# Expert rows scaled by their shares in the expert stage, attention gathers without a bounds check, both pair additions on VectorE, and another order of GpSimd work in the fill

### What does this kernel compute?

```python
h = tok(x, value)                       # embedding rows and values, both layer-normed
h = h + mingru(layernorm(h))            # gates, candidates, scan along the length
h = h + moe(layernorm(h))
h = h + attention(layernorm(h))         # 8 heads, k and v from the other half of the batch
h = h + last(layernorm(h))              # adds only the layer norm here

def moe(xf):                            # 16000 rows, 64 experts of 256 slots, top 2
    scores = sigmoid(xf @ gate_w.T)
    top_scores, top_idx = top_k(scores, 2)
    top_scores = top_scores / (top_scores.sum(-1) + 1e-20) * 2.5
    pos = running count of the row's expert          # its slot; a slot >= 256 is dropped
    buf[expert, pos] = xf row
    y = (silu(buf @ w1) * (buf @ w3)) @ w2           # per expert
    y_pairs = y[expert, pos], 0 where dropped
    return silu(xf @ sw1) * (xf @ sw3) @ sw2 + (y_pairs * top_scores).sum(over the 2)
```

### What was edited?

The four columns behind each row of x3 and x_rows now carry the two scores and the two expert numbers, so the gather of the expert stage brings them with each slot's row. VectorE works out each slot's share from them, and ScalarE multiplies it in as it moves y_ps to y. A dropped slot now points to an added row of zeros in y_slots. The attention gathers lose their bounds check, the setup block loses its share arithmetic, GpSimd no longer touches the pairs, and in the first four steps GpSimd splits q and k ahead of its gathers.

```diff
+ROW = D + 4
-            "x_rows": nc.dram_tensor("x_rows", (B * L, D), ...
-            "y_slots": nc.dram_tensor("y_slots", (SLOTS, D), ...
+            "x_rows": nc.dram_tensor("x_rows", (B * L, ROW), ...
+            "y_slots": nc.dram_tensor("y_slots", (SLOTS + 1, D), ...
...
@@ front, sync
-                if s := it(6):
-                    sp.wait_ge(x3_ready, s.b + 1)
+                if s := it(7):
+                    sp.wait_ge(masked, s.b + 1)
+                    sp.wait_ge(scores_set, s.b + 1)
                     sp.dma_start(dram["x_rows"]..., x3[:, s.q4, :, :]).then_inc(rows_stored[s.q4], 16)
@@ front, end of vector
-            dve.tensor_tensor(keep["slots"][:, :, :], slot_0[:, :, :], late[:, :, :], ALU.add)
+            known = n.done(dve.tensor_tensor(slot_0[:, :, :], slot_0[:, :, :], late[:, :, :], ALU.add))
+            dve.wait_ge(dve_done, known)
+            cut = n.done(dve.tensor_scalar(slot_0[:, :, :], slot_0[:, :, :], float(SLOTS), None, ALU.min))
+            dve.wait_ge(dve_done, cut)
+            dve.tensor_copy(keep["slots"][:, :, :], slot_0[:, :, :])
@@ experts, scalar
-                    act.copy(y[:, s.q2, :, :].rearrange("p (e u) d -> p e (u d)", e=2),
-                             y_ps[:, :, :2 * D]).then_inc(y_copied, 1)
+                    act.wait_ge(shares_ready, s.b + 1)
+                    for u in range(4):
+                        last = act.activation(y[:, s.q2, u, :], y_ps[:, u // 2, u % 2 * D:(u % 2 + 1) * D], ACT.Copy,
+                                              scale=share[:, s.q2, u:u + 1])
+                    last.then_inc(y_copied, 1)
@@ experts, vector
+            def shares(s):
+                dve.wait_ge(x_there[s.q4], s.b4 * 64 + 64)
+                if s.after(2):
+                    dve.wait_ge(y_copied, s.b - 1)
+                a, b = xs[:, s.q4, :, D], xs[:, s.q4, :, D + 1]
+                mine = own[:, 2 * s.b:2 * s.b + 2, :].rearrange("p e u -> p (e u)")
+                n.done(dve.tensor_tensor(first[:, 0, :], xs[:, s.q4, :, D + 2], mine, ALU.is_equal))
+                n.done(dve.tensor_tensor(first[:, 1, :], a, b, ALU.subtract))
+                both = n.done(dve.scalar_tensor_tensor(out=total[:, 0, :], in0=a, scalar=1e-20, in1=b, op0=ALU.add, op1=ALU.add))
+                dve.wait_ge(share_step, both)
+                n.done(dve.reciprocal(total[:, 1, :], total[:, 0, :]))
+                chosen = n.done(dve.tensor_tensor(first[:, 0, :], first[:, 0, :], first[:, 1, :], ALU.mult))
+                dve.wait_ge(share_step, chosen)
+                score = n.done(dve.tensor_tensor(first[:, 1, :], first[:, 0, :], b, ALU.add))
+                dve.wait_ge(share_step, score)
+                dve.scalar_tensor_tensor(out=share[:, s.q2, :], in0=first[:, 1, :], scalar=2.5, in1=total[:, 1, :],
+                                         op0=ALU.mult, op1=ALU.mult).then_inc(shares_ready, 1)
...
                     dve.tensor_tensor(e_hid[:, s.q2, :], e_hid[:, s.q2, :], hid_ps[:, CAP:], ALU.mult).then_inc(e_hid_ready, 1)
+                    shares(s)
                 if s := it(4):
                     dve.wait_ge(shared_down, s.b + 1)
@@ attention, setup block
-                pool.memset(y[:, :, :, :], 0.0).then_inc(pool_done, 1)
-                pool.memset(v[:, :, :, :, :], 1.0).then_inc(pool_done, 1)
...
-                sp.wait_ge(ones_there, 16)
...
-                (seven dependent VectorE operations: slots to int32, the shares of all rows)
+                n.done(dve.memset(v[:, :, :, :, :], 1.0))
@@ attention, gpsimd
-                        in_offset=bass.IndirectOffsetOnAxis(ap=slots_i[...], axis=0),
-                        bounds_check=SLOTS - 1, oob_is_err=False,
+                        in_offset=bass.IndirectOffsetOnAxis(ap=slots[...], axis=0),
...
-                if s := it(0):
-                    gather(s, 0, 5)
-                if s := it(1):
-                    add_second(s, scale_second(s))
-                if s := it(3):
-                    split_rest(s, 0, q_rest)
-                ...
+                filling = it.i < 4
+                if filling:
+                    if projected:
+                        split_rest(projected, 0, q_rest)
+                        split_rest(projected, 1, k_rest)
+                    gather(gathered, 0, 4)
+                    if summed:
+                        root(summed, var4_ready, 0, rstd4_ready, x4_ready)
+                    gather(gathered, 4, 2 * C)
+                else:
+                    (the order of before, without the pairs)
@@ attention, vector
-                  (t = 1 and 2: four scalar_tensor_tensor of 125x128, h += share * first pair)
+            def add_pairs(s):
+                dve.wait_ge(y_there[s.q2], s.b2 * 128 + 128)
+                here = h[:, bass.ds(tile(s), C), :]
+                one = n.done(dve.tensor_tensor(here, here, pair_rows(s, 0), ALU.add))
+                dve.wait_ge(vec_done, one)
+                dve.tensor_tensor(here, here, pair_rows(s, 1), ALU.add).then_inc(pairs_added, 1)
...
-                        if t == 6:
-                            dve.wait_ge(combined, done(summed))
-                            stats_of(summed, 0, (0, 1))
-                        if t == 8:
+                        if t == 8:
+                            add_pairs(summed)
+                            stats_of(summed, 0, (0, 1))
+                        if t == 10:
                             taken = stats_of(summed, 0, (2, 3))
                             moments_of(summed, 0, taken)
```

More of the change, by code:

```diff
@@ L112, in build @@
             "w_t": sb("w_t", [128, 6, 128]),
-            "top_scores": sb("top_scores", [T, NT, 2]),
-            "slots": sb("slots", [T, NT, 2]),
+            "slots": sb("slots", [T, NT, 2], I32),
             "who": sb("who", [128, E * 2], I32),
@@ L117, in build @@
         dram = {
-            "x_rows": nc.dram_tensor("x_rows", (B * L, D), F32, kind="Internal").ap(),
-            "y_slots": nc.dram_tensor("y_slots", (SLOTS, D), F32, kind="Internal").ap(),
+            "x_rows": nc.dram_tensor("x_rows", (B * L, ROW), F32, kind="Internal").ap(),
+            "y_slots": nc.dram_tensor("y_slots", (SLOTS + 1, D), F32, kind="Internal").ap(),
             "x_t": nc.dram_tensor("x_t", (B, D, L), F32, kind="Internal").ap(),
@@ L177, in front @@
         scan = sb("scan", [D, 2, L])
-        x3 = sb("x3", [T, 4, C, D])
+        x3 = sb("x3", [T, 4, C, ROW])
         x3_t = sb("x3_t", [D, 2, L])
@@ L187, in front @@
         tagged = sb("tagged", [T, 2, C, 2, 2, E], BF16)
-        expert = sb("expert", [T, 2, C, 2])
         hot = sb("hot", [T, 2, C, 2, E], BF16)
@@ L227, in front @@
         masked = sem("masked")
+        scores_set = sem("scores_set")
         rank_ready = sem("rank_ready")
@@ L327, in scores @@
                 act.wait_ge(top_ready, s.b + 1)
[L328 to L329 removed]
+                act.activation(x3[:, s.q4, :, D:D + 2], top8[:, s.q2, :, 0:2], ACT.Sigmoid).then_inc(scores_set, 1)
             def copy_x3t(s):
@@ L398, in body @@
                         act.wait_ge(rows_stored[s.q4], s.b4 * 16)
-                    norm(now, 2, x3[:, s.q4, :, :], h_rows(s), x3_ready)
+                    norm(now, 2, x3[:, s.q4, :, :D], h_rows(s), x3_ready)
                 if s := it(4):
@@ L456, in transpose_x3 @@
                 for c in range(C):
-                    last = pe.transpose(x3t_ps[:, c * T:(c + 1) * T], x3[:, s.q4, c, :], ident[:T, :T])
+                    last = pe.transpose(x3t_ps[:, c * T:(c + 1) * T], x3[:, s.q4, c, :D], ident[:T, :T])
                 last.then_inc(x3t_ready, 1)
@@ L587, in experts_as_floats @@
                 dve.wait_ge(dve_done, found)
-                return n.done(dve.tensor_copy(expert[:, s.q2, :, :], top_i[:, s.tile():s.tile() + C, 0:2]))
+                return n.done(dve.tensor_copy(x3[:, s.q4, :, D + 2:], top_i[:, s.tile():s.tile() + C, 0:2]))
             def route(s, known):
@@ L596, in route @@
                 lit = n.done(dve.tensor_tensor(
-                    hot[:, s.q2, :, :, :].rearrange("p c k e -> p (c k) e"),
-                    bc(expert_no[:, :], 1, 2 * C, [T, 2 * C, E]),
-                    bc(expert[:, s.q2, :, :].rearrange("p c k -> p (c k)"), 2, E, [T, 2 * C, E]), ALU.is_equal))
+                    hot[:, s.q2, :, :, :], expert_no[:, :].unsqueeze(1).unsqueeze(2).to_broadcast([T, C, 2, E]),
+                    bc(x3[:, s.q4, :, D + 2:], 3, E, [T, C, 2, E]), ALU.is_equal))
                 dve.wait_ge(dve_done, lit)
@@ L858, in experts @@
         xt = sb("xt", [D, 4, L])
-        xs = sb("xs", [128, 4, 4, D])
+        xs = sb("xs", [128, 4, 4, ROW])
+        own = sb("own", [128, E, 2])
+        first = sb("first", [128, 2, 4])
+        total = sb("total", [128, 2, 4])
+        share = sb("share", [128, 2, 4])
+        zeros = sb("zeros", [1, D])
         xst = sb("xst", [D, 2, 4 * 128])
@@ L875, in experts @@
```

(86 more changed lines are left out.)

3 lines of the change are left out of this document (2 added, 1 removed).

### Where does the old version spend its time?

The page is one execution under the profiler, slowest core; times in us unless marked ns, Lnnn a source line. Parts: engine busy times, 40 slices in busy tenths (PEclk is TensorE's granted clock), DMA queues, the critical chain, the costliest instruction groups (busy, mean ns, idle before and its releaser), DMA issues.

```text
span 1701.6 us, 25422 instructions
## 1 busy us (share of the span) xinstructions
PE 1350.1 (79%) x7435; PEld 683.7 (40%) x7435; DVE 1384.3 (81%) x3549; ACT 1207.2 (71%) x2630; POOL 1101.6 (65%) x959
## 2 busy tenths in 40 slices
PE   0356766666559996048999999999999999999996
PEld 0244444444336664023444444444444444444442
DVE  4599999999845555148999999999999999999882
ACT  2689999999734442016878787878787878787876
POOL 6888888886237774876567676666666676765111
PEclk9878777887869998557999999999999999999998
DMA  2122212221126773146374747464646465555430
GB/s 53 35 59 60 66 55 59 60 66 46 49 77 181 190 202 110 29 60 79 53 91 60 86 64 89 62 81 66 84 61 77 63 80 61 74 66 71 60 49 19
DMA packets 175126, 125.65 MB, mean 74 GB/s; under 512 B 53713, under 2 KB 169020, under 8 KB 174988
## 3 DMA queue, kind: packets, MB, share of 16 engines
q1 hardware_dynamic: 140172, 98.67, 35.2%
q0 software_dynamic: 34816, 25.35, 7.5%
HBM read 48.90 MB, written 32.96 MB: 48 GB/s over the span
## 4 chain that ended last, share of the span: by engine, by line
PE 28%; DVE 21%; issue 6%; POOL 3%; DMA 1%; SPq 1%; ACT 0%; POOLq 0%; ACTq 0%
DVE top L1499 12%; PE max_ps L1341 8%; PE s_ps L1354 8%; PE o_ps L1372 8%; DVE h L1517 4%; PE misc L1330 2%; POOL y_pairs L1184 2%; PE misc L1322 1%; DVE top_parts L1507 1%; DVE o L1546 1%; DMA q_st<-top_rows 1%; SPq L1255 1%; DVE c_stats L1525 1%; DVE o_inv L1541 1%; DVE c_mom L1532 1%
## 5 line engine op out<-in xcount | busy, mean ns | idle before, releaser
L1417 ACT ACTIVATE p<-s_ps 125x500 f32<-125x500 f32 x1024 | 553.2, 590 | 163.5 <-PE s_ps L1354 154.4
L1499 DVE TENSOR_REDUCE top<-max_ps 125x2 f32<-125x1000 f32 x512 | 599.4, 1189 | 60.1 <-PE max_ps L1341 54.7
L1341 PE MATMUL max_ps<-k_st,q_st 96*125 96x500 bf16 x1024 | 391.7, 386 | 28.0 <-DVE top L1499 14.4
L1354 PE MATMUL s_ps<-q_st,k_st 98*125 98x500 bf16 x1024 | 402.0, 394 | 9.4 <-DMA q_st<-top_rows 5.4
L1184 POOL DMA_INDIRECT y_pairs<-y_slots,slots_i x256 | 328.4, 1283 | 72.0 <-issue 72.0
L1372 PE MATMUL o_ps<-p,v 125*17 125x500 f32 x2048 | 264.0, 588 | 0.3
L1354 PEld LDWEIGHTS s_ps<-q_st,k_st 98*125 98x125 bf16 x1024 | 138.1, 135 | 294.8 <-ACT p L1417 201.7
L1341 PEld LDWEIGHTS max_ps<-k_st,q_st 96*125 96x125 bf16 x1024 | 141.7, 139 | 102.1 <-DVE top L1499 46.6
L1194 POOL TENSOR_TENSOR c_rstd<-c_var,minus_half 125x4 f32<-125x4 f32 x64 | 66.0, 1031 | 162.7 <-DVE c_var L1536 161.8
L273 POOL DMA_INDIRECT g<-in_L_tok_emb_table,ids_t x116 | 149.3, 1287 | 32.9 <-issue 32.0
L925 POOL DMA_INDIRECT xs<-x_rows,who x128 | 120.9, 944 | 48.5 <-issue 37.8
(11 more groups left out here) (186 smaller groups left out, 2709.7 us busy)
## 6 DMA issues: line engine op xcount, KB each, us to landing
q_st<-q_parts SPq DMA_DIRECT2D x192, 125.0 KB
k_st<-k_parts SPq DMA_DIRECT2D x192, 125.0 KB, 7.5
y_slots<-y SPq DMA_DIRECT2D x32, 256.0 KB
x_rows<-x SPq DMA_DIRECT2D x32, 250.0 KB
x_t<-x_t SPq DMA_DIRECT2D x32, 250.0 KB, 2.5
xt<-x_t SPq DMA_DIRECT2D x32, 250.0 KB
out_h<-res SPq DMA_DIRECT2D x32, 250.0 KB
w<-in_L_ffn_w SPq DMA_DIRECT2D x96, 64.0 KB
```

Of the source, the lines that this page charges most:

```text
L1341: last = pe.matmul(max_ps[:T, t % 2, k, :L], q_st[:NROW, s.q4, head, c * T:(c + 1) * T], k_st[:NROW, s.q4 ^ 1, head, :], start=True, stop= ...
L1354: pe.matmul(s_ps[:T, k, :L], k_st[:, s.q4 ^ 1, head, c * T:(c + 1) * T], q_st[:, s.q4, head, :], start=True, stop=True).then_inc(products, 1)
L1417: act.activation(p[:, t // 4 % 2, t % 4, k, :], s_ps[:T, k, :L], ACT.Exp, scale=float(D) ** -0.5).then_inc(exps, 1)
L1499: dve.tensor_reduce(top[:, t // 8, t // 2 % 4, t % 2 * 2:t % 2 * 2 + 2], max_ps[:T, t % 2, :, :L], axis=AX.X, op=ALU.max, negate=True).the ...
```

### How fast was the old version?

| what | value |
| --- | --- |
| median of 3 runs | 1704.94 us (1703.94 to 1705.29) |
| the profiled execution's own time | 1703.34 us |
| its span in the profile | 1701.6 us |
| PE busy | 1350.1 us, 79% |
| DVE busy | 1384.3 us, 81% |
| ACT busy | 1207.2 us, 71% |
| POOL busy | 1101.6 us, 65% |
| 540 to 640 us (expert stage), of 100 us | PE 96.56, DVE 55.70, ACT 41.27, POOL 75.60 |
| 1000 to 1200 us (attention), of 200 us | PE 194.49, DVE 190.05, ACT 163.58, POOL 135.30 |

### What did the forecast say?

TensorE nearly full in the expert stage, GpSimd's chain in the fill, TensorE and VectorE almost full in the steady part. 1704.9 + 11 - 4 - 9 + 1 = 1704, eased to 1700 us; range 1682 to 1714.

### Did it help?

The kernel now needs 2.0% more time.

The changed kernel takes 1738.45 us (median of 4 runs, 1736.77 to 1742.08), the kernel before 1704.44 us beside it: a ratio of 1.0202 (95% interval 1.0187 to 1.0216), so it is 34 us slower. The profiled execution has a span of 1734.7 us.

A forecast was written before the change was run, and what follows sets the result against it.

The forecast's parts named there:

- The gain of up to 0.9 us at t = 1 and 2 is about given back at t = 8 to 10: no change: Steady attention part: VectorE's cheaper additions gain early in a batch, crowding among later maxima takes it back; no net change.
- the eased GpSimd: Less GpSimd work on the pairs should ease VectorE a little, taking the summed 1704 us to 1700 us.
- the strongest way to the other side: Steady part: crowding at t = 8 costs 0.4 us more per batch than gained, 12 us in all, giving 1713 us.
- VectorE's idle time of 11.7 us in 300: Steady part before the change: VectorE was said to wait only 11.7 us in 300 for TensorE.
- VectorE's additions: 1.4 us less per batch: Steady part: four additions of 0.698 us become two of 0.68 us, so VectorE gains 1.4 us per batch of 28.6.
- Expert stage: Seven small VectorE operations, 1.2 us against 0.8 us slack, stretch each step by 0.35 us: plus 11 us over 32 steps.
- The four scaled evictions: Expert stage: ScalarE's four scaled evictions instead of one copy still fit in the step.
- Setup: Attention setup loses share arithmetic and a memset, so the first gather should come 4 us earlier.
- Fill: GpSimd is the chain; splits first take off 6 us, shorter unchecked gathers 3 more: minus 9 us.
- Unchecked gathers: Fill: 3 us less, counted as a half chance that a gather without bounds check is shorter.
- The front's end: End of the front, before the expert stage: two more operations cost plus 1 us.

### Why was the prediction wrong?

The prediction was 1700 us with a range of 1682 to 1714; the changed kernel took 1738.45 us, 2.0% more than before.

**The cause.** A batch of the attention stage has 16 steps, one maximum of VectorE in each. VectorE's additions of the gathered pairs moved from steps 1 and 2 to step 8, and the statistics behind them from 6 and 8 to 8 and 10. With both put back (the additions at step 2, the statistics at 6 and 8), and all else of the change kept, the kernel took 1683.4 us: 55 us less than the changed kernel and 20 us less than before. This placement is the main cause, and it is shown. A batch of the steady attention part took 28.70 us before, 30.45 on average after, and 28.23 with the old places.

**Its parts.** With the additions alone put back to step 2 the kernel took 1697.5 us, so 41 of the 55 us go with the crowd around step 8: the additions join the statistics, the split of the maxima and the normalising of o, 2.9 us of small work between two maxima for 2.1 before. TensorE works one maximum ahead of VectorE and idles 1.1 us. The other 14 us go with the late chain: the variance comes two steps later, GpSimd's root waits for it, the addition of the attention output stands behind the root in program order, and VectorE waits 1.3 us for that addition. The split into 41 and 14 holds in this order only. With GpSimd's two operations swapped and the additions left at step 8, the kernel took 1723.0 us, 15.5 us less. In the batches whose clock stays up the two parts are alike and cost more together than one by one: 28.23 us with neither, 28.86 with the late chain alone, 28.96 with the crowd and the swap, 30.25 with both. Why they compound was not isolated. A version with the additions behind the maximum of step 9 and all the statistics at step 10 took 1744.7 us, so the order within these steps does not help. In the kernel before, the later statistics alone cost 7 us (1710.4 us).

**The step that failed: "The gain of up to 0.9 us at t = 1 and 2 is about given back at t = 8 to 10: no change".** This step let the VectorE time freed in steps 1 and 2 of a batch pay for the crowd in steps 8 to 10, and put the steady part at nothing, or 4 us less for the eased GpSimd. It named the right place, and the crowding was also named as the strongest way to the other side, at 0.4 us per batch and 1713 us. The net measured 1.75 us per batch, 28.70 to 30.45. Three things were missing. First, the loss at step 8 was set against VectorE's saving as if both could be summed. With the additions at step 2 and the statistics in their old places, a batch gained 0.5 us over the kernel before; with them at step 8 and the statistics behind, a batch lost 1.5 us even where the clock stayed up (30.25). That the time saved at steps 1 and 2 can't be carried to step 8, as each maximum needs its product, is the reading of this and was not tested by itself. Second, the delay of the variance was not followed to GpSimd and back: 14 us. Third, the clock was left out: after the change TensorE ran at 1.2 GHz for 3.4 us in each of 15 batches of the steady part, which before had no such dip. In the changed kernel that is an estimated 5 us, from 30.57 less 30.25 us in 15 batches. In the run with the swapped GpSimd operations a batch took 28.96 us without the dip and 30.56 with it, an estimated 22 us in 14 batches. The prediction also read VectorE's idle time of 11.7 us in 300 as waiting for TensorE; its row puts 10.0 of it there, which changes nothing.

**VectorE's additions: 1.4 us less per batch, right in size.** The four scaled additions of 125x128, 0.698 us each, became two of 125x512 at 0.68 and 0.69 us. The mean of 0.698 hides two sizes. Two of the four took 0.34 us each, beside a gather. The other two took 1.02 and 1.12 us, around GpSimd's multiply of the second pair, as in this batch of the kernel before:

```profile
926.77 0.60 DVE L1517 SCALAR_TENSOR_TENSOR h<-y_pairs,top_scores,h 125x128 f32<-125x128 f32 x2
...
928.40 2.07 DVE L1517 SCALAR_TENSOR_TENSOR h<-y_pairs,top_scores,h 125x128 f32<-125x128 f32 x2
```

```profile
927.87 1.27 POOL L1184 DMA_INDIRECT y_pairs<-y_slots,slots_i  x1 [0.30 <-issue]
929.17 1.15 POOL L1206 TENSOR_TENSOR y_pairs<-y_pairs,top_scores 125x512 f32<-125x512 f32 x1
```

The Trainium skill, "SBUF — State Buffer", section "Who interferes with whom", says that a VectorE instruction with two SBUF inputs contends with a GpSimd instruction that reads SBUF. By that rule the multiply, which reads SBUF, can hold them up. The trace agrees for the addition of 1.12 us, which starts at 929.3 and lies beside the multiply. It agrees only in part for the one of 1.02 us, which starts at 928.40, 0.8 us ahead of the multiply as the profile has it, and beside a gather.

**Expert stage: predicted plus 11 us, measured plus 6.7** from its first gather to the setup. The forecast was that seven small operations for the shares, between the hidden layer and the addition to h, delay that addition and with it TensorE's shared down product, by 0.35 us per step. They do delay it: the addition came every 4.80 us in most steps before and comes every 5.09 after, 0.29 us more. Two sizes were off. The operations overlap and take 0.9 us, not 1.2. And before, GpSimd's gathers, at 4.99 us per step, already held the stage back, so only part of the 0.29 us lengthened it. The four scaled evictions take 1.14 us for 0.585 and fit, as was said. This stretch varies: up to the attention setup, the five kernels with this code took 6 to 10 us more than the one before.

**Setup, without its share arithmetic and a memset: predicted minus 4 us, measured minus 4.0.**

**Fill, from the first attention gather to the first product: predicted minus 9 us, measured minus 15.5.** With the splits first, five gathers of about 1.57 us with their gaps and three multiply-and-add pairs of GpSimd at about 2.4 us leave its chain ahead of the first split: an estimated 15 us, where I had put 6. Unchecked gathers were put at 3 us less in all. Each took 1.21 us for 1.27, an estimated 1.4 us for the 24 ahead of the first split, and 1 us went to a new wait of that split. These parts were not tried one by one. With the additions at step 2 the same stretch is only 11.7 to 11.8 us shorter than before, so the later additions help in the fill.

**The front's end, with two more operations: predicted plus 1 us.** The first gather of the expert stage starts at 494.97 us, against 495.47 before, and between 495.1 and 495.9 in the four other kernels with this code: no loss stands out.

So the parts outside the steady attention stage sum to minus 13 us (predicted minus 1), and the steady part, put at about minus 4 us, took 46.5 us more from the first product to the end.

### What carries over to other kernels?

Where two engines are both nearly full and only one buffer ahead of each other, ask of a moved operation not how long it is but how much other work already stands between the same two buffer turns: 1.4 us of VectorE work took 1.6 us per batch more at step 8 than at step 2 (30.45 against 28.86 us), with the late statistics in both. When a result is made later, follow it through every engine whose program has it ahead of something unrelated: here GpSimd's root held back an addition that was ready. And test a placement with nothing else changed, as a change that loses 34 us can hold a gain of 20.

### What did the runs show of the hardware?

In the three kernels with the additions at step 8 or 9 the granted clock fell to 1.2 GHz for some 3.4 us in 9 to 15 batches of the steady part. In the kernel before, with early or late statistics, and in the ones with the additions at step 2 it stayed at 2.4 GHz, but for a single dip in the one that also had its statistics early. The cost of a dip is not fixed: 0.3 us per batch in the changed kernel (30.25 to 30.57 us), 1.6 us with GpSimd's operations swapped (28.96 to 30.56 us) and with the additions at step 9 (30.13 to 31.75 us). In the first two, stretches of 7 or 8 batches with dips alternated with stretches without. With dips these two take about the same 30.56 us, so a saving of 1.3 us per batch, seen where the clock stays up, was taken back. Which wait sets off a dip was not isolated: the changed kernel's 1.1 us wait of TensorE stands in batches with and without a dip. The Trainium skill, "TensorE: Matmul & The Clock Gate", section "A second HAM failure mode: psum-queue depth-cycling", tells of a kernel whose TensorE idles briefly and often between groups of matmuls and whose clock oscillates for it. The rows here agree in part: dips appear with short waits of TensorE, from 1000 to 1300 us none over 1.6 us. But the kernels without dips have short waits too, up to 1.2 us.

A gather of 125 rows took GpSimd 1.27 us with a bounds check and 1.21 without in the fill, and one of 128 rows 0.94 us in the expert stage, with rows of 512 bytes and with rows of 528 bytes alike. So 16 bytes more in a row did not matter to GpSimd; why the gather of fewer rows takes longer was not tried.
